# Edge totals of layers 0 to 2 kept in a ring of 32 pairs, their scatters moved partly into the node stages of a graph network

**Profile.** The page is one execution under the profiler, slowest core; times in us unless marked ns, Lnnn a source line. Parts: engine busy times, 40 slices in busy tenths (PEclk is TensorE's granted clock), DMA queues, the critical chain, the costliest instruction groups (busy, mean ns, idle before and its releaser), DMA issues. The chain is left out here.

```text
span 4337.3 us, 90188 instructions
## 1 busy us (share of the span) xinstructions
PE 3313.4 (76%) x21184; PEld 2923.0 (67%) x21184; DVE 3152.8 (73%) x10691; ACT 1811.4 (42%) x4838; POOL 2409.7 (56%) x2869
## 2 busy tenths in 40 slices
PE   2777777666577777799967777789977777787887
PEld 1666666555576767777756666677767777776776
DVE  3677776888666766688866666678877777776887
ACT  0111111566411212177732222257753333336888
POOL 1555665888555565566645555520025555556776
PEclk9888888899788888899978888899998988889999
DMA  9311222777411122298821121258841111124776
GB/s 357 126 42 47 50 51 78 233 261 256 150 34 43 46 49 48 66 298 292 284 52 42 45 48 47 50 198 298 298 158 34 41 42 44 45 55 167 257 258 230
DMA packets 424004, 565.51 MB, mean 130 GB/s; under 512 B 218799, under 2 KB 242381, under 8 KB 420487
## 3 DMA queue, kind: packets, MB, share of 16 engines
q1 hardware_dynamic: 295142, 315.59, 24.2%
q0 software_dynamic: 81680, 114.98, 9.9%
q10 hardware_dynamic: 47088, 133.90, 7.9%
HBM read 349.68 MB, written 233.74 MB: 135 GB/s over the span
## 5 line engine op out<-in xcount | busy, mean ns | idle before, releaser
L577 POOL DMA_INDIRECT aggregates<-arena,meta x784 | 793.8, 1012 | 916.1 <-ACT arena L971 330.9
L1255 DVE TENSOR_TENSOR_SCAN arena<-wide,arena,bank 128x256 f32<-128x256 f32 (+1 forms) x1164 | 782.7, 727 | 412.6 <-remote 350.8
L564 POOL DMA_INDIRECT xg<-x_after,meta x588 | 584.4, 994 | 251.5 <-issue 250.6
L1057 ACT ACTIVATE arena<-arena,shift,rstd 128x160 f32<-128x160 f32 x1600 | 697.2, 508 | 61.9 <-DVE shift L1334 59.9
L793 PE MATMUL bank<-ident,msg 128*128 128x128 f32 x2352 | 371.9, 301 | 259.6 <-DVE arena L1255 195.2
L812 PE MATMUL bank<-w,arena 128*128 128x98 f32 (+1 forms) x1568 | 383.0, 331 | 222.6 <-ACT arena L981 104.3
L793 PEld LDWEIGHTS bank<-ident,msg 128*128 128x128 f32 x2352 | 301.6, 156 | 290.0 <-issue 251.6
L971 ACT ACTIVATE arena<-bank 128x162 f32<-128x162 f32 x392 | 113.7, 306 | 888.9 <-remote 374.3
L1403 DVE BATCH_NORM_STATS2 stats<-arena 128x6 f32<-128x160 f32 x1600 | 453.0, 313 | 40.7 <-DVE arena L1396 7.2
L812 PEld LDWEIGHTS bank<-w,arena 128*128 128x128 f32 x1568 | 276.9, 221 | 253.0 <-issue 205.7
L1031 ACT ACTIVATE nT<-bank 128x640 f32<-128x640 f32 x400 | 279.4, 699 | 251.5 <-PE bank L903 137.3
(11 more groups left out here) (172 smaller groups left out, 7177.8 us busy)
## 6 DMA issues: line engine op xcount, KB each, us to landing
arena<-aggregates SPq DMA_DIRECT2D x400, 324.0 KB
x_after<-arena ACTq DMA_DIRECT2D x300, 320.0 KB
arena<-x_after SPq DMA_DIRECT2D x300, 320.0 KB
aggregates<-arena ACTq DMA_DIRECT2D x25, 1296.0 KB, 11.1
arena<-nodes SPq DMA_DIRECT2D x100, 320.0 KB
out<-arena SPq DMA_DIRECT2D x100, 320.0 KB
aggregates<-arena,meta POOLq DMA_INDIRECT x784
xg<-x_after,meta POOLq DMA_INDIRECT x588
```

Source lines behind the costliest of these rows:

```text
L564: gp.indirect_dma_start(xg[:, k % XGR, 4 + t * F:4 + (t + 1) * F], None, xtab[l], at).then_inc(gathered[k], 16)
L577: gp.indirect_dma_start(agg, at, tot[:, kk % TRING, t, 0:AW], None, bounds_check=NP - 1, oob_is_err=False).then_inc(spread[kk], 16)
L1057: last = nc.scalar.activation(row, row, ACT.Identity, bias=shift[:, kk, t:t + 1], scale=rstd[:, kk, t:t + 1])
L1255: last = nc.vector.tensor_tensor_scan(aggT[:, slot, c, :], flags_all[:, bass.ds(row, 2 * P)], turned_msg, before, ALU.mult, ALU.add)
```

**Timings so far.**

| | before |
|---|---|
| median of three runs | 4337.56 us |
| profiled execution, own time | 4339.01 us |
| profiled span | 4337.3 us |
| PE busy | 3313.4 us (76%) |
| DVE busy | 3152.8 us (73%) |
| ACT busy | 1811.4 us (42%) |
| POOL busy | 2409.7 us (56%) |
| mean granted TensorE clock | 0.888 |

**Reference program.**

```python
dst = jnp.minimum((50000 * jax.random.uniform(jax.random.fold_in(_gk, 3), (25000,)) ** 2.0).astype(jnp.int32), 49999)
...
agg = jax.ops.segment_sum(edge_feat, edge_dst, num_segments=n)
agg = agg * (1.0 / np.sqrt(NUM_NEIGHBORS))
ms = agg[:, :MUL0 + MUL1]
mv = agg[:, MUL0 + MUL1:].reshape(n, MUL0 + MUL1, 3)
c_s, c_v = _lin(ms, mv, W2_s, W2_v, node_attr)
conv = jnp.concatenate([c_s, c_v.reshape(n, -1)], axis=1)
sc = jnp.concatenate([sc_s, sc_v.reshape(n, -1)], axis=1)
angle = 0.1 * (ms @ W3) * node_attr * (1.0 / np.sqrt(MUL0 + MUL1))
cos, sin = (jnp.cos(angle), jnp.sin(angle))
return cos * sc + sin * conv
...
x = _layernorm(x + _L0_gnn_ref(x, ...), axis=-1)
```

**Change tried.** In layers 0 to 2 ScalarE writes the totals to a ring of 32 pairs in the upper half of a tile that is otherwise unused there. GpSimd's stream of the edge stage is written out without a loop: it gathers by indices in the resident table of all pairs, and issues scatters behind the gathers, in layer 0 from the 20th pair on, two tiles a pair; in layers 1 and 2 from the eighth on, four tiles for three pairs. What is left is sent after the last gather, and GpSimd then adds to a count of landed pairs. SyncE's aggregate load of a block waits for the number of pairs that the block needs; a small sum over the destinations, made once at the start, gives that number, and SyncE reads it from SBUF for each block. All totals must be copied before the first aggregate load, since they share memory. ScalarE's edge loop is written out in these layers. In layers 1 and 2 the first 32 blocks read their gates from the resident table; later blocks and the marks of layer 1 come behind the left scatters in GpSimd's order, the marks now written straight to their tile. Layer 3 keeps its old order.

```diff
+LRING = 32
+HELD = (0, 1, 2)
+SCATTER_LAG = [20, 8, 8]
+SCATTER_RATE = [2.0, 4 / 3, 4 / 3]
+OWN_GATES = 32
...
+        held = wide[:, EP // 2:EP // 2 + LRING * 2 * AW].rearrange("p (r t c) -> p r t c", r=LRING, t=2)
...
-                        if l or within(q, RING, NPAIR):
-                            wait(sp, spread[k], slot_count(l, k, turn - 1) * 32)
+                        freed = edge_count(l, q - RING) if not isinstance(q, int) or q >= RING else edge_count(l, -1)
+                        wait(sp, msg_ready, freed)
+                        wait(sp, tot_out[1], freed)
...
-                for k in range(RING):
-                    sp.wait_ge(spread[k], 32 * slot_uses[k] * (l + 1))
+                if l in HELD:
+                    for t in range(2):
+                        sp.wait_ge(tot_out[t], edge_count(l, NPAIR - 1))
+                else:
+                    for k in range(RING):
+                        sp.wait_ge(spread[k], 32 * slot_uses[k] * (l + 1))
+                if l == HELD[0]:
+                    sp.wait_ge(needed_ready, 1)
...
+                    if l in HELD:
+                        pairs_needed = sp.value_load(needed[0:1, bass.ds(at, 1)], min_val=1, max_val=NPAIR)
+                        sp.wait_ge(landed, pairs_needed + (l - HELD[0]) * NPAIR)
...
-                def edge_moves(q, k, turn):
-                    if within(q, 0, NPAIR):
-                        gp.wait_ge(meta_in[k], slot_count(l, k, turn) * 16)
-                        wait(gp, turned, edge_count(l, q - XGR))
+                for k in range(NRING):
+                    wait(gp, stored[k], l * node_uses[k] * 16)
+
+                def gather(q):
+                    wait(gp, turned, edge_count(l, q - XGR))
+                    if l == 0:
+                        wait(gp, y_ready, edge_count(l, q - XGR))
+                    for t in range(2):
+                        at = bass.IndirectOffsetOnAxis(ap=meta_all[:, q, t:t + 1].bitcast(i32), axis=0)
                         if l == 0:
-                            wait(gp, y_ready, edge_count(l, q - XGR))
-                        alone(gp, passed["gp"])
-                        for t in range(2):
-                            at = bass.IndirectOffsetOnAxis(ap=meta[:, k, t:t + 1].bitcast(i32), axis=0)
-                            if l == 0:
-                                gp.indirect_dma_start(xg[:, k % XGR, t * XW:(t + 1) * XW], None, (front, back_rows)[t], at).then_inc(gathered[k], 16)
-                            else:
-                                gp.indirect_dma_start(xg[:, k % XGR, 4 + t * F:4 + (t + 1) * F], None, xtab[l], at).then_inc(gathered[k], 16)
-                    if within(q, 6, NPAIR + 6):
-                        kk, tt = back(k, turn, 6)
-                        if l == 0 and isinstance(q, int) and q == 6:
+                            gp.indirect_dma_start(xg[:, q % XGR, t * XW:(t + 1) * XW], None, (front, back_rows)[t], at).then_inc(gathered[q % RING], 16)
+                        else:
+                            gp.indirect_dma_start(xg[:, q % XGR, 4 + t * F:4 + (t + 1) * F], None, xtab[l], at).then_inc(gathered[q % RING], 16)
+
+                def scatter(p, t):
+                    if l < 3:
+                        gp.wait_ge(tot_out[t], edge_count(l, p))
+                    else:
+                        gp.wait_ge(tot_summed, p + 1)
+                    rows = held[:, p % LRING, t, :] if l in HELD else tot[:, p % TRING, t, 0:AW]
+                    at = bass.IndirectOffsetOnAxis(ap=meta_all[:, p, 2 + t:3 + t].bitcast(i32), axis=0)
+                    gp.indirect_dma_start(agg, at, rows, None, bounds_check=NP - 1, oob_is_err=False).then_inc(spread[p % RING], 16)
+
+                def has_landed(first, p):
+                    for k in range(RING):
+                        uses = len(range(k, p + 1, RING))
+                        if uses:
+                            gp.wait_ge(spread[k], slot_count(l, k, uses - 1) * 32)
+                    gp.sem_inc(landed, p + 1 - first)
+
+                if l in HELD:
+                    sent = 0
+                    for q in range(NPAIR):
+                        gather(q)
+                        if l == 0 and q == SCATTER_LAG[l]:
                             for n in range(Z_OPEN):
                                 gp.wait_ge(zeroed[n], 16 * len(range(n, ZRUNS, Z_OPEN)))
-                        if l < 3:
-                            gp.wait_ge(tot_out[1], edge_count(l, q - 6))
-                        else:
-                            gp.wait_ge(tot_summed, q - 5)
-                        alone(gp, passed["gp"])
-                        for t in range(2):
-                            at = bass.IndirectOffsetOnAxis(ap=meta[:, kk, 2 + t:3 + t].bitcast(i32), axis=0)
-                            gp.indirect_dma_start(agg, at, tot[:, kk % TRING, t, 0:AW], None,
-                                                  bounds_check=NP - 1, oob_is_err=False).then_inc(spread[kk], 16)
-
-                for k in range(NRING):
-                    wait(gp, stored[k], l * node_uses[k] * 16)
-                steps(gp, 0, NPAIR + 6, EDGE_STEADY, edge_moves)
+                        while sent < int((q - SCATTER_LAG[l] + 1) * SCATTER_RATE[l]):
+                            scatter(sent // 2, sent % 2)
+                            sent += 1
+                    counted = 0
+                    for n in range(sent, 2 * NPAIR):
+                        scatter(n // 2, n % 2)
+                        if n % 2:
+                            has_landed(counted, n // 2 - 3)
+                            counted = n // 2 - 2
+                    has_landed(counted, NPAIR - 1)
+                else:
+                    for q in range(NPAIR + 6):
+                        if q < NPAIR:
+                            gather(q)
+                        if q >= 6:
+                            for t in range(2):
+                                scatter(q - 6, t)
...
+                if l in (1, 2):
+                    gp.sem_inc(attr_copied, OWN_GATES)
+                    marked = 0
+                    for b in range(OWN_GATES, NBLK, 2):
+                        while l == 1 and marked < NPAIR and 66 + 2.6 * marked < 3.4 * (b - 3):
+                            bring_marks(marked)
+                            marked += 1
+                        bring_gates(b, b % NRING)
+                    if l == 1:
+                        for q in range(marked, NPAIR):
+                            bring_marks(q)
+                else:
+                    steps(gp, 0, NBLK + (l == 3), NODE_STEADY, node_moves, NRING)
...
+            nc.tensor.matmul(bank[0][0:1, 3 * P:3 * P + NBLK], ones[0:NPAIR, 0:1], begun, start=True, stop=True)
...
+                        slot = (q - 4) % LRING if l in HELD else kk % TRING
+                        to = held if l in HELD else tot
+                        if l in HELD:
+                            if t == 0 and q - 4 >= LRING:
+                                wait(act, spread[kk], slot_count(l, kk, tt - LRING // RING) * 32)
+                        elif t == 0 and (l or within(q, 8, NPAIR + 8)):
                             wait(act, spread[k], slot_count(l, k, turn - 1) * 32)
                         if l < 2:
-                            last = nc.scalar.activation(tot[:, kk % TRING, t, 0:AW], tb[t][:, 0:AW], ACT.Copy)
+                            last = nc.scalar.activation(to[:, slot, t, 0:AW], tb[t][:, 0:AW], ACT.Copy)
...
-                steps(act, 0, NPAIR + 4, EDGE_STEADY, edge_copies)
+                steps(act, 0, NPAIR + 4, (NPAIR + 4, NPAIR + 4) if l in HELD else EDGE_STEADY, edge_copies)
...
+            link(nc.vector.memset(begun, float(BT * P)))
+            link(nc.vector.tensor_tensor_scan(block_ends, later1[:, 0:NBLK], begun, 0.0, ALU.mult, ALU.add))
+            link(nc.vector.tensor_scalar(begun, block_ends, dst1[:, 0:1], None, ALU.is_gt))
...
+            nc.vector.tensor_scalar(needed[:, :], bank[0][0:1, 3 * P:3 * P + NBLK], 1.0, None, ALU.max).then_inc(needed_ready, 1)
...
-                                gate = gates[:, k, j, 1:2] if l == 0 else attr[:, k, j, 0:1]
+                                if l == 0:
+                                    gate = gates[:, k, j, 1:2]
+                                elif isinstance(b, int) and b < OWN_GATES:
+                                    gate = gate_all[:, b * BT * 3 + 3 * j:b * BT * 3 + 3 * j + 1]
+                                else:
+                                    gate = attr[:, k, j, 0:1]
```

More of the change, by code:

```diff
@@ L160, in steps @@
         body(q, q % ring, q // ring)
-    with eng.Fori(0, (hi - lo) // ring) as i:
-        for k in range(ring):
-            body(i * ring + (lo + k), k, i + lo // ring)
+    if hi > lo:
+        with eng.Fori(0, (hi - lo) // ring) as i:
+            for k in range(ring):
+                body(i * ring + (lo + k), k, i + lo // ring)
     for q in range(hi, last):
@@ L212, in build @@
```

(40 more changed lines are left out.)

**After the run.** The edit cost 1.0% of the run time.

The changed kernel takes 4380.44 us (median of ten runs, 4369.6 to 4396.28) against 4338.25 us for the kernel before (ten runs on the same chip). The ratio is 1.0104, with a 95% interval from 1.0081 to 1.0128: it is slower by 1.0%, about 42 us. The profiled execution has a span of 4368.0 us against 4337.3 us.

A forecast was written before the change was run, and what follows sets the result against it. It took waits between engines as the bound in the edge stages, and TensorE and the DMA engines as nearly full in layer 1's node stage. Sum: 4337.6 - 15.5 - 13 - 4 = 4305 us, range 4240 to 4335.

The forecast's parts named there:

- the rest is neutral: All parts of the change outside the three priced gains, the leftover scatters of layers 1 and 2 among them: no effect.
- The leftover of some 20 pairs in layers 1 and 2 needs about 50 us of GpSimd, which hides.: Node stages of layers 1 and 2: leftover scatters, about 50 us of GpSimd, hide behind blocks needing early pairs only.
- The pace comes from the waits between TensorE, VectorE and ScalarE: Steady edge stages, 6.45 us a pair: no engine is full, waits between these three set the pace, their work is unchanged.
- 4 us for the edge loops: Edge stages: fewer scatters, and gathers never behind a waiting scatter, may shorten some pairs, 4 us in all.
- The start of layer 0, 15.5 us: Start of layer 0: gathers reading the resident table run ahead, six pairs take 38.7 us instead of 54.2, saving 15.5 us.
- The turn to the nodes, 13 us: Edge-to-node turn: the aggregate load, 4.4 us after the last copy of totals, needs only that copy; three layers give 13 us.
- The way to the other side: Node stages: SyncE's count reads and scatters among full DMA engines cost 0.2 us for each of 300 blocks, 4365 us; slower 0.11.

**Why the prediction was wrong.**

The prediction was 4305 us, faster by 0.7%, between 4240 and 4335; measured were 4380.44 us, slower by 1.0%.

**The main cause.** In the node stage of layer 1 the change lets GpSimd gather the marks of the destinations in a first run of 26 indirect DMAs and then in runs of three to six, 0.3 us apart, some of them parted by nothing but a copy of 0.2 us. The kernel before sent two and then paused for more than 1 us. During a run the other engines come to a stand although they need none of its data; VectorE went on 1.5 us after a run of six. The stage grew from 358 to 479 us. With the old marks put back into the changed kernel the stage took 360 us and the kernel 0.9768 times the time before (0.9727 to 0.9808) instead of 1.0104; the new marks alone in the kernel before made it 1.0224 times as long. The prediction gave the marks no term at all; they fell under its "the rest is neutral". It read the diff for what it moves, and passed over a rewrite whose number of gathers is the same. Only the pauses between them had gone. The other stages of the changed kernel together were 90 us faster than before, so this one stage decided the sign.

**"The leftover of some 20 pairs in layers 1 and 2 needs about 50 us of GpSimd, which hides."** This step failed in its size and in its form. By the diff's own rates (from the eighth pair on, four tiles for three pairs) 38 pairs are left in these layers; 20 is the number of layer 0. In layer 1 the scatters behind the last gather took 115 us of GpSimd, from 1712 to 1827 with few pauses, and the last pairs of the edge stage, 5 us each in the loop, took much longer: one of them 40 us, from 1722.12 to 1762.39 on ScalarE. From the last gather to the first node transpose it took 115 us; with a pause after every two scatters, 39 us. So a free engine isn't enough: nothing hid, and the others stood still. Rows of ScalarE in the changed kernel during this run, where it waited for nothing that the profile shows:

```profile
1728.45 0.49 ACT L1004 ACTIVATE nT<-bank 128x384 f32<-128x384 f32 x1 [5.96 <-remote]
1743.95 0.31 ACT L1016 ACTIVATE wide<-bank 128x162 f32<-128x162 f32 x1 [15.01 <-remote]
1760.23 0.30 ACT L1016 ACTIVATE wide<-bank 128x162 f32<-128x162 f32 x1 [15.98 <-remote]
```

**"The pace comes from the waits between TensorE, VectorE and ScalarE"; 4 us for the edge loops.** The term was far too small, in both directions. In the loops of layers 1 and 2 the change leaves 3 1/3 issues for a pair and a pause of about 1.1 us after three or four of them, and layer 1 fell from about 6.5 to 5.1 us a pair, while TensorE's granted clock went from 0.89 to 0.98 in the window from 1500 to 1600. In layer 0 four issues a pair stayed, and a pair takes 7.5 us instead of 6.45. Before, runs of four and of eight took turns there, as a scatter often had to wait for its totals; with scatters 20 pairs behind that wait is gone, and from 400 to 700 17 of 22 runs are of eight or more, where it was 17 of 30. That the length of the runs sets the pace of these loops is argued from the same signature and not shown by itself. That the deferral is behind it is shown: with the lag set to six pairs in all three layers the edge stages took 682, 646 and 662 us, and with the deferral, on the same chip, 756, 602 and 611. The waits of this kind stood in the trace of before, among others as ScalarE's 132.5 us in the edge stage of layer 1 (from 1200 to 1790) with the releaser "remote"; they were taken for part of the chain between the engines. In the same stretch of 590 us VectorE's scan has 158.5 us of such waits.

**The start of layer 0, 15.5 us.** The wait was rightly named, the pace behind it was not. The gathers no longer wait for the small index loads, and the first goes out at 40.89 instead of 60.01. But they don't follow each other at 6.45 us a pair while the table is cleared: the first and the seventh lie 60 us apart, not 39, with waits for VectorE and TensorE. The tenth gather of front rows was issued at 138.82 before, and at 127.39 in the changed kernel, 11.4 us earlier. What the prediction put at nothing, that no scatter goes out before twenty pairs are gathered, then gave more: from the tenth to the twentieth a pair takes 5.0 us, where it took 6.7 before, and the twentieth gather comes 28.6 us earlier (177.26 and 205.83). The slower loop behind it ate this up again. GpSimd in the changed kernel:

```profile
40.89 1.25 POOL L580 DMA_INDIRECT xg<-front,meta_all  x1 [37.30 <-DVEq L1222]
...
100.95 0.94 POOL L580 DMA_INDIRECT xg<-front,meta_all  x1 [15.80 <-DVE yv L1326]
...
127.39 0.94 POOL L580 DMA_INDIRECT xg<-front,meta_all  x1 [4.59 <-PE bank L823]
...
132.38 0.94 POOL L580 DMA_INDIRECT xg<-front,meta_all  x1 [2.79 <-DVE yv L1326]
```

**The turn to the nodes, 13 us.** The wait went as forecast, but hardly reached the time. In layer 1 the first aggregate load starts 1.07 us after the last copy of totals instead of 4.42:

```profile
1825.60 0.31 ACT L1016 ACTIVATE wide<-bank 128x162 f32<-128x162 f32 x1 [0.97 <-PE bank L854]
...
1826.98 5.09 SPq L503 DMA_DIRECT2D arena<-aggregates  x5
```

That is 3.4 us, and it is 3.5 and 3.4 us in layers 0 and 2, 10 us for the three. But the node stages of layers 0 and 2, which contain it, became only 0.2 and 2.7 us shorter. Both gains are small beside the effects that were missed.

**The way to the other side.** Slower was given 0.11, for a count read before each load and scatters among full DMA engines. Neither was it: the node stages of layers 0 and 2, which have both, took 417.0 and 348.9 us against 417.2 and 351.6. That the time came near the 4365 us named for it is chance.

**What stays open.** Why a run stops the others isn't shown. In the kernel before with additional gathers in the node stage of layer 2, TensorE's own matmuls drift apart during a run of 16 of them (3054 to 3074), with nothing that they wait for:

```profile
3069.76 0.43 PE L900 MATMUL bank<-sc_cols,nT 128*128 128x160 f32 x1 [1.01 <-issue]
...
3071.87 0.42 PE L900 MATMUL bank<-sc_cols,nT 128*128 128x160 f32 x1 [1.68 <-issue]
...
3073.97 0.27 PE L901 MATMUL bank<-sc_cols,nT 128*128 128x64 f32 x1 [1.68 <-issue]
...
3076.06 0.27 PE L901 MATMUL bank<-sc_cols,nT 128*128 128x64 f32 x1 [1.83 <-issue]
```

Matmuls of 0.3 to 0.4 us start 2.1 us apart. How engines get their instructions or see their semaphores could be behind that, but it is only argued, and no run here separates the two. A supply of instructions that stalls only during a run, also for loops, would fit these rows as well; what the runs exclude is that written-out code by itself makes this loss. The Trainium skill, on its page "SBUF — State Buffer", section "SBUF: two separate sides", says that among engines only the port pair shared by VectorE and GpSimd is contended, and that TensorE and ScalarE never wait for anyone there. By that rule TensorE's gaps are no SBUF contention, and a lock between VectorE and GpSimd alone isn't the explanation. No run here tests the rule; the trace shows only that TensorE is slowed as well, by the rows above. How much of layer 3's -17.8 us belongs to the change is open too; with one and the same code that stage took from 706 to 743 us on three chips, and from 731 to 743 on one.

**What to carry to other kernels.**

Read how a queue that GpSimd fills is filled, not only how busy the engine is. Here indirect DMAs in twos with a pause of more than a microsecond behind them left the other engines alone, and in fours with a wait for their landing they still stretched a stage of 339 us to 377. Runs of 4, 6, 8 and 16 made VectorE stand for 1.5, 4.1, 7.4 and 18.2 us. The waits between a few issues and the next can be what keeps a kernel fast, so a rewrite that removes them has to be priced like a change of work. Waits without a visible releaser that end just after a run of issues on another engine are one group, and belong in the sum.

**What was unexpected of the hardware.**

A run of indirect DMAs from GpSimd, one in 1.25 to 1.3 us, held up engines that shared no data with it: 1.5 us of standing at a run of 4, 7.4 us at 8, 18.2 us at 16, with VectorE going on 1.8 and 3.1 us after the last issue of the runs of 8 and 16. The DMA engines weren't full at that time (share 0.52 from 3054 to 3077, against 0.89 from 3110 to 3200 in the same stage, with spaced gathers). A run doesn't stop them at its first issue: VectorE worked on for 4.2 and 4.6 us into the runs of 8 and 16. Three or four issues followed by a pause of 1.1 us cost little enough that the edge loop ran at 5.1 us a pair. And the same kernel before took 4338 us on one chip and 4411 and 4415 us on two others.
